# Twofold norms with one root in two expert layers, and a scale and shift moved into ScalarE's turned copy

**Profile.** One profiled execution on the slowest core, in us unless ns is written; L12 is line 12 of the kernel. 1 busy time (PEld: TensorE's weight loads), 2 busy tenths in 40 slices (PEclk: granted clock), 3 DMA queues, 4 the chain that ended last, 5 costly groups with the idle time before them and its releaser, 6 DMA issues. The chain is left out here.

```text
span 1358.7 us, 18577 instructions
## 1 busy us (share of the span) xinstructions
PE 894.4 (66%) x6838; PEld 592.0 (44%) x6840; DVE 854.7 (63%) x1896; ACT 499.8 (37%) x1064; POOL 166.0 (12%) x198
## 2 busy tenths in 40 slices
PE   3775786793667766465657767867648576755547
PEld 1233355572255344364433443745435452444435
DVE  6874545726643769977478635646455456798775
ACT  1642131151412248754335312121414131786532
POOL 0441001020420000000106200010114100000010
PEclk7895896985786888555779658978859768965558
DMA  6000000000000000000000000000000000000000
GB/s 209 1 1 0 1 1 1 1 2 1 0 1 1 1 1 0 1 0 1 1 6 0 1 1 0 1 1 2 2 1 0 1 0 1 0 1 1 1 0 6
DMA packets 3004, 8.59 MB, mean 6 GB/s; under 512 B 1593, under 2 KB 1593, under 8 KB 2721
## 3 DMA queue, kind: packets, MB, share of 16 engines
q1 hardware_dynamic: 2914, 7.41, 1.8%
HBM read 7.08 MB, written 0.34 MB: 5 GB/s over the span
## 5 line engine op out<-in xcount | busy, mean ns | idle before, releaser
L457 PE MATMUL banks<-p_embed,xn 82*64 82x82 f32 x112 | 21.1, 344 | 126.6 <-DVE xn L425 126.6
L2406 PE MATMUL banks<-attn_diag,attn_e 82*82 82x82 f32 x512 | 66.8, 309 | 41.1 <-DVE attn_z L2648 22.3
L2406 PEld LDWEIGHTS banks<-attn_diag,attn_e 82*82 82x82 f32 x512 | 61.3, 220 | 54.2 <-issue 31.8
L2420 PE MATMUL banks<-attn_frac,attn_vals 82*64 82x82 f32 x512 | 42.5, 349 | 59.0 <-DVE attn_frac L2683 59.0
L437 POOL TENSOR_TENSOR ffn_sums<-ffn_sums,neg_half 82x4 f32<-82x4 f32 x28 | 27.7, 1005 | 425.9 <-DVE ffn_sums L422 425.9
L1651 ACT ACTIVATE ffn_probs<-banks 82x984 f32<-82x984 f32 x40 | 37.3, 982 | 100.9 <-PE banks L1540 100.9
L457 PEld LDWEIGHTS banks<-p_embed,xn 82*64 82x64 f32 x112 | 12.7, 159 | 133.5 <-DVE xn L425 133.5
L537 POOL TENSOR_TENSOR mamba_drive<-mamba_spread_b,mamba_dtx 128x328 f32<-128x328 f32 x64 | 57.2, 901 | 70.4 <-DVE mamba_dtx L761 36.2
L2420 PEld LDWEIGHTS banks<-attn_frac,attn_vals 82*64 82x64 f32 x512 | 35.9, 225 | 66.4 <-DVE attn_frac L2683 33.2
L825 DVE TENSOR_TENSOR_SCAN mamba_state<-banks,mamba_drive 128x328 f32<-128x328 f32 x64 | 53.4, 834 | 14.3 <-issue 7.2
L1583 DVE TENSOR_REDUCE ffn_maxima<-banks 82x4 f32<-82x328 f32 x80 | 47.9, 660 | 13.7 <-PE banks L1551 13.7
(11 more groups left out here) (433 smaller groups left out, 2417.1 us busy)
## 6 DMA issues: line engine op xcount, KB each, us to landing
p_rest<-p_rest_dram SPq DMA_DIRECT2D x1, 2474.0 KB
low<-p_low_rest_dram SPq DMA_DIRECT2D x1, 1524.5 KB
patches<-p_patches_dram SPq DMA_DIRECT2D x3, 288.0 KB, 3.8
p_pairs<-p_pairs_dram SPq DMA_DIRECT2D x1, 514.0 KB
p_scan<-p_scan_dram SPq DMA_DIRECT2D x1, 419.5 KB
p_narrow_rest<-p_narrow_rest_dram SPq DMA_DIRECT2D x1, 381.0 KB
h<-p_text_dram SPq DMA_DIRECT2D x2, 164.0 KB
out_dram<-h SPq DMA_DIRECT2D x4, 82.0 KB
```

The source lines that it names most:

```text
L457: last = pe.transpose(w.psum[bank][0:f, u * TP:(u + 1) * TP], src[:, u, :], w.ident[0:TP, 0:TP])
L2406: last = pe.matmul(ps[4 + par][0:TP, (2 * c + t) * TP:(2 * c + t + 1) * TP], e[:, i, par, c, t * TP:(t + 1) * TP], diag[:, j % 2, 2 * par ...
L2420: last = pe.matmul(ps[6 + tile % 2][par * D:(par + 1) * D, 0:TP], vals[:, 2 * (tile // 2) + t, hd * D:(hd + 1) * D], frac[:, j % STEPS, pa ...
```

**Timings so far.**

- median of three runs: 1360.59 us (1359.35 to 1365.64)
- the profiled execution, its own time: 1360.61 us
- its span, first to last instruction: 1358.7 us
- busy: PE, DVE, ACT, POOL: 894.4, 854.7, 499.8, 166.0 us
- mean granted clock of TensorE: 0.741 of full

**Reference program.**

```
h = h + L1_ffn(_layernorm(h))      # "ffn1" in the kernel
h = h + L2_ffn(_layernorm(h))      # "ffn2"
h = h + L3_ffn(_layernorm(h))      # "ffn3"

_layernorm(x) = (x - mean) / sqrt(var + 1e-5)

# L3_ffn begins with a second layer norm of what it is given
xn = (x - mu) * rsqrt(var + 1e-5) * gamma + beta
logits = xn @ Wr + br              # then top 2 of 8 experts

# L2_ffn begins with a root-mean-square norm of what it is given
h2 = x * rsqrt(mean(x * x) + 1e-6) * ln1_w
q, k, v = ...                      # x itself is used again: x = x + attention

# L1_ffn ends with a small two-layer net between two layer norms over 16-wide heads
n = layernorm(mixed, ln_g, ln_b)           # eps 1e-8, gain and bias per head column
mid = relu(n @ fc1 + b1); out = mid @ fc2 + b2
f = layernorm(masked(out) + n, fnorm_g, fnorm_b)
gate = softmax(f @ fgate.T); result = f * gate
```

**Patch.** In ffn3 `normalize` gets `again=1e-5`: from the one sum of squares it makes v (1 + 1e-5) + 1e-10 where it made v + 1e-5, and the root of that is the factor of both norms together. The second `normalize` and its two roots on GpSimd are gone, and the one multiply raises `xn_ready`.

In ffn2 a new function, `squared_rows`, does sums, mean and squares (the first half of what `normalize` did, which calls it too). Then VectorE makes two statistics from the sum of squares, `twice` for both norms together and `sums` for the first alone; GpSimd takes four roots, those of `twice` ahead; VectorE multiplies the centred tiles by the first into `rn`, which raises `turn_in`, and behind that by the second in place, which gives `w.xn`.

In ffn1 the multiply by the root raises `t_in` itself. Gain and bias are applied twice: by ScalarE in the copy of the turned tiles (there a column's gain is one value per partition: two new operands, `f1_ln_gb` and `f1_fn_gb`, of 64 partitions by 2, appended in the middle of the blob `rest`), and by VectorE into a new tile `f_g`, which the mask, the residual and the last products read.

```
-def normalize(dve, steps, groups, eps, var_ready, rstd_ready, base, centre=True, ready=None):
-
-
+def normalize(dve, steps, groups, eps, var_ready, rstd_ready, base, centre=True, ready=None, again=0.0):
+
+    squared_rows(dve, steps, [t[0:4] for t in groups], centre)
+    f, back = groups[0][0].shape[2], len(groups) - 1
+    for i, (src, dst, squares, sums) in enumerate(groups):
+        wait_back(steps, dve, back - i)
+        dve.tensor_scalar(sums, sums, (1.0 + again) / f, eps * again if again else eps, ALU.mult, ALU.add
+                          ).then_inc(var_ready, 1)
+    for i, (src, dst, squares, sums) in enumerate(groups):
+        dve.wait_ge(rstd_ready, base + i + 1)
+        ins = dve.tensor_tensor(dst, dst if centre else src, wide(sums, f), ALU.mult)
+        if ready is None:
+            steps.did(ins)
+        else:
+            ins.then_inc(ready, 1)
+
+
+def squared_rows(dve, steps, groups, centre=True):
...
-            for i in range(2):
-                roots(pool, w, [s for s, in per_group(sums)], var_ready, rstd_ready, i * GROUPS)
+            roots(pool, w, [s for s, in per_group(sums)], var_ready, rstd_ready, 0)
...
-            normalize(dve, v_step, per_group(w.h, w.xn, squares, sums), 1e-5, var_ready, rstd_ready, 0)
-            v_step.wait(dve)
-            normalize(dve, v_step, per_group(w.xn, w.xn, squares, sums), 1e-5, var_ready, rstd_ready, GROUPS,
-                      ready=xn_ready)
+            normalize(dve, v_step, per_group(w.h, w.xn, squares, sums), 1e-5, var_ready, rstd_ready, 0, ready=xn_ready,
+                      again=1e-5)
...
-                    act.activation(w.xT[0:D, g, :], ps[g][0:D, 0:COLS], ACT.Copy).then_inc(t_ready, 1)
+                    if i == 1:
+                        act.activation(w.xT[0:D, g, :], ps[g][0:D, 0:COLS], ACT.Copy).then_inc(t_ready, 1)
+                    else:
+                        gain = (w.f1_ln_gb, w.f1_fn_gb)[i // 2]
+                        act.activation(w.xT[0:D, g, :], ps[g][0:D, 0:COLS], ACT.Identity, scale=gain[:, 0:1],
+                                       bias=gain[:, 1:2]).then_inc(t_ready, 1)
...
-                    v_step.did(dve.tensor_tensor(rows4(dst, g), rows4(dst, g), wide(total(g), 16), ALU.mult))
-                for vec, op in ((gain, ALU.mult), (bias, ALU.add)):
-                    for g in range(GROUPS):
-                        wait_back(v_step, dve, GROUPS - 1)
-                        v_step.did(dve.tensor_tensor(rows4(dst, g), rows4(dst, g), each(vec[:, :], R), op))
-                v_step.wait(dve)
-
-            heads_norm(mixed, f_n, 1, w.f1_ln_g, w.f1_ln_b)
-            for g in range(GROUPS):
-                dve.tensor_scalar(tiles(f_nz, g), tiles(f_n, g), 0.0, None, ALU.not_equal).then_inc(t_in, 1)
-            dve.wait_ge(t_in, GROUPS)
+                    dve.tensor_tensor(rows4(dst, g), rows4(dst, g), wide(total(g), 16), ALU.mult).then_inc(t_in, 1)
+                dve.wait_ge(t_in, 2 * (i - 1) * GROUPS + GROUPS)
+                for g in range(GROUPS):
+                    v_step.did(dve.tensor_tensor(rows4(end, g), rows4(dst, g), each(gain[:, :], R), ALU.mult))
+                for g in range(GROUPS):
+                    wait_back(v_step, dve, GROUPS - 1)
+                    v_step.did(dve.tensor_tensor(rows4(end, g), rows4(end, g), each(bias[:, :], R), ALU.add))
+
+            heads_norm(mixed, f_n, f_g, 1, w.f1_ln_g, w.f1_ln_b)
+            for g in range(GROUPS):
+                wait_back(v_step, dve, GROUPS - 1)
+                v_step.did(dve.tensor_scalar(tiles(f_nz, g), tiles(f_g, g), 0.0, None, ALU.not_equal))
+            v_step.wait(dve)
...
-            heads_norm(mixed, mixed, 2, w.f1_fn_g, w.f1_fn_b)
-            for g in range(GROUPS):
-                dve.sem_inc(t_in, 1)
+            heads_norm(mixed, mixed, f_g, 2, w.f1_fn_g, w.f1_fn_b)
...
-            for i in range(3):
-                roots(pool, w, [s for s, in per_group(sums)], var_ready, rstd_ready, i * GROUPS)
+            for i, stat in enumerate((twice, sums, sums)):
+                roots(pool, w, [s for s, in per_group(stat)], var_ready, rstd_ready, i * GROUPS)
...
-            def rms(i):
-                normalize(dve, v_step, per_group(w.xn, rn, squares, sums), 1e-6, var_ready, rstd_ready, i * GROUPS,
-                          centre=False, ready=turn_in)
-
-            normalize(dve, v_step, per_group(w.h, w.xn, squares, sums), 1e-5, var_ready, rstd_ready, 0)
-            v_step.wait(dve)
-            rms(1)
+            both = per_group(w.h, w.xn, squares, sums, rn, twice)
+            squared_rows(dve, v_step, [t[0:4] for t in both])
+            for g, (_, _, _, total_sq, _, scale) in enumerate(both):
+                wait_back(v_step, dve, GROUPS - 1 - g)
+                dve.tensor_scalar(scale, total_sq, (1.0 + 1e-6) / D, 1e-5 * 1e-6, ALU.mult, ALU.add).then_inc(var_ready, 1)
+            for _, _, _, total_sq, _, _ in both:
+                dve.tensor_scalar(total_sq, total_sq, 1.0 / D, 1e-5, ALU.mult, ALU.add).then_inc(var_ready, 1)
+            for g, (_, centred, _, _, scaled, scale) in enumerate(both):
+                dve.wait_ge(rstd_ready, g + 1)
+                dve.tensor_tensor(scaled, centred, wide(scale, D), ALU.mult).then_inc(turn_in, 1)
+            for g, (_, centred, _, root, _, _) in enumerate(both):
+                dve.wait_ge(rstd_ready, GROUPS + g + 1)
+                v_step.did(dve.tensor_tensor(centred, centred, wide(root, D), ALU.mult))
...
+    for name, key in (("f1_ln_gb", "ln"), ("f1_fn_gb", "fnorm")):
+        v[name] = np.stack([np.tile(x[f"L1_ffn_{key}_{part}"].reshape(-1), 4) for part in "gb"], 1)
```

More of the change, by code:

```diff
@@ L85 @@
              ("f1_gate_b", 16, (1,)), ("f1_ln_g", TP, (16,)), ("f1_ln_b", TP, (16,)), ("f1_fn_g", TP, (16,)),
-             ("f1_fn_b", TP, (16,)), ("a2_Wq", 128, (4, D)), ("a2_woT", 128, (4, D)), ("f2_ln1", D, (1,)),
+             ("f1_fn_b", TP, (16,)), ("f1_ln_gb", D, (2,)), ("f1_fn_gb", D, (2,)), ("a2_Wq", 128, (4, D)), ("a2_woT", 128, (4, D)), ("f2_ln1", D, (1,)),
              ("f2_ln2", 2 * D, (1,)), ("f2_w13", 128, (HID2,)), ("f2_w2T", 128, (len(CHUNKS2), D)), ("a3_bo", 1, (D,)),
@@ L198, in allocate @@
     w.f1_fn_b = t["f1_fn_b"]
+    w.f1_ln_gb = t["f1_ln_gb"]
+    w.f1_fn_gb = t["f1_fn_gb"]
     w.a2_Wq = t["a2_Wq"]
@@ L419, in normalize @@
         steps.did(dve.tensor_reduce(sums, squares, X, ALU.add))
-    for i, (src, dst, squares, sums) in enumerate(groups):
-        wait_back(steps, dve, back - i)
-        dve.tensor_scalar(sums, sums, 1.0 / f, eps, ALU.mult, ALU.add).then_inc(var_ready, 1)
-    for i, (src, dst, squares, sums) in enumerate(groups):
-        dve.wait_ge(rstd_ready, base + i + 1)
-        ins = dve.tensor_tensor(dst, dst if centre else src, wide(sums, f), ALU.mult)
-        if ready is None:
-            steps.did(ins)
-        else:
-            ins.then_inc(ready, 1)
 def roots(pool, w, all_sums, var_ready, rstd_ready, base):
@@ L1686, in ffn1 @@
         f_n, f_nz, hx = sb("f_n", [TP, NT, D]), sb("f_nz", [TP, NT, D]), sb("hx", [TP, NT, D])
+        f_g = sb("f_g", [TP, NT, D])
         fg, fstat = sb("fg", [TP, NT, 4]), sb("fstat", [TP, NT])
@@ L1925, in _, with heads_norm @@
             v_step.wait(dve)
-            def heads_norm(src, dst, i, gain, bias):
+            def heads_norm(src, dst, end, i, gain, bias):
                 def total(g):
@@ L1974, in _ @@
                 wait_back(v_step, dve, GROUPS - 1)
-                v_step.did(dve.tensor_tensor(tiles(mixed, g), tiles(mixed, g), tiles(f_n, g), ALU.add))
+                v_step.did(dve.tensor_tensor(tiles(mixed, g), tiles(mixed, g), tiles(f_g, g), ALU.add))
             v_step.wait(dve)
-            heads_norm(mixed, mixed, 2, w.f1_fn_g, w.f1_fn_b)
-            for g in range(GROUPS):
-                dve.sem_inc(t_in, 1)
+            heads_norm(mixed, mixed, f_g, 2, w.f1_fn_g, w.f1_fn_b)
             for g in range(GROUPS):
@@ L1997, in _ @@
                 wait_back(v_step, dve, GROUPS - 1)
-                v_step.did(dve.tensor_tensor(rows4(mixed, g), rows4(mixed, g), wide(tiles(fg, g).rearrange(
+                v_step.did(dve.tensor_tensor(rows4(f_g, g), rows4(f_g, g), wide(tiles(fg, g).rearrange(
                     "p u n -> p (u n)"), 16), ALU.mult))
@@ L2001, in _ @@
                 wait_back(v_step, dve, GROUPS - 1)
-                v_step.did(dve.tensor_tensor(tiles(w.h, g), tiles(w.h, g), tiles(mixed, g), ALU.add))
+                v_step.did(dve.tensor_tensor(tiles(w.h, g), tiles(w.h, g), tiles(f_g, g), ALU.add))
             v_step.wait(dve)
@@ L2015, in ffn2 @@
         sb, sem, sems = layer_memory(nc, ctx, w, f"ffn2_{w.p}")
-        squares, sums = sb("squares", [TP, NT, D]), sb("sums", [TP, NT])
+        squares, sums, twice = sb("squares", [TP, NT, D]), sb("sums", [TP, NT]), sb("twice", [TP, NT])
         rn = sb("rn", [TP, NT, D])
@@ L2227, in _ @@
             v_step.wait(dve)
-            rms(2)
```

(2 more changed lines are left out.)

**After the run.** The edit saved 1.7% of the run time.

| | before | changed |
|---|---|---|
| median of four runs each, on one chip | 1363.12 us (1359.35 to 1366.25) | 1340.31 us (1336.49 to 1342.35) |
| the profiled execution: own time, span | 1360.61, 1358.7 us | 1339.74, 1337.8 us |
| mean granted clock | 0.741 | 0.746 |

The ratio of the changed kernel to the one before is 0.9834 (95% interval 0.9813 to 0.9856), 19.6 to 25.4 us of 1360.6 less. The forecast was 1335.1 us, with 1330 to 1341 as its range.

What follows compares the result with a forecast made beforehand. Bound by serial norm chains in which one engine works at a time. Per pass 1.815 + 1.555 + 4.04 + 5.36 = 12.77 us, both passes 25.54, off 1360.61: 1335.07, said as 1335.1 us; range 1330 to 1341.

Steps and rivals of the forecast that it cites:

- a held-up `rn`: ffn2: second multiply into `rn` waits for the third root, 0.99 us later; 1 us of it widened the range.
- ffn1: Both norms: TensorE starts 2.00 and 1.74 us earlier, less 0.185 each for ScalarE's copy: 1.815 and 1.555 us a pass.
- the cover: ffn1: VectorE's idle time left after its moved steps, before the results it takes: 0.65 and 1.0 us.
- The rival by which the moved work lies bare: ffn1: VectorE's moved steps come late and results wait, losing up to 7.5 us: 1342.6 us. Chance 0.04.
- ffn2: Multiply into `rn` replaces that into `xn`, 4.04 us earlier a pass; the added work costs nothing.
- The cover of the rotary product: ffn2: the last multiply into `xn` ends 1.1 us before the first rotary product would begin, so costs nothing.
- GpSimd's added roots: ffn2: rival that they delay the second multiply into `rn` by 0.99 us: 1337.1 us. Chance 0.10.
- ffn3: One norm's multiply raises `xn_ready` 5.36 us earlier in each pass; everything behind moves as one.
- I take no difference: TensorE's clock rise set to zero effect; ffn3's hidden matmuls priced at 2.6 us less to 6.4 more a pass.
- the third rival: TensorE's clock rises later in one or more layers, 6 to 18 us in sum: 1341 to 1353 us. Chance 0.05.
- Theory A: Posed after measuring: shorter ffn2 (4.1 us) shifts attn3 against the clock's moves, which alone makes attn3's second fall to half clock.
- C: Posed after measuring: attn3's length varies by chance from one execution to the next.

Runs made afterwards that it cites:

- the first nine experiments: ffn3, ffn2, ffn1 or blob changed alone; changed and before kernels with delay; changed with ffn3 constant matmuls, with roots reordered, with delay plus matmuls: 1330.37 to 1369.85 us.
- the last kernel: Changed kernel plus two-multiply delay ending ffn2, ten constant matmuls in ffn3, 24 and 12 in ffn1: median 1332.53 us, ratio 0.9802.

**Why the prediction came out as it did.**

The time (1340.31) lies in the range, 5.2 us above the forecast. The two profiled spans differ by 20.9 us, the sum said 25.54. The range held it partly by luck: its upper end was made of the runs' spread and of a held-up `rn`, and neither is what was missing from the sum.

- **ffn1** right: 3.3 us a pass, forecast 3.37. The copies take 620 ns (forecast 622), the cover is 0.80 and 1.04 us (0.65 and 1.0). The rival by which the moved work lies bare is out.
- **ffn2** right: TensorE's start after the layer's came from 395.15 - 386.64 = 8.51 to 387.34 - 382.87 = 4.47, so 4.04 as forecast; the layer is 4.20 and 4.06 shorter. The cover of the rotary product is 1.17 us, forecast 1.1.
- **GpSimd's added roots** hold nothing up: the second multiply into `rn` (387.84) and the first into `xn` lie inside the second pair of roots and take 0.42 us, the pair 1.98. The lock between VectorE and GpSimd that the Trainium skill states (page "SBUF — State Buffer", section "SBUF: two separate sides") does not show in the four-root stretch either, as far as GpSimd's rough records go. That the order of the roots counts, the run with the first norm's ahead shows: TensorE 1.96 us later.
- **ffn3** right for the chain, 5.35 us of 5.36, and 0.2 us (first pass) and 0.6 (second) too much for the layer, since the hidden matmuls take 12.00 us. In the second pass they account for 0.3 of the 0.6; the other 0.3 stays open.
- **The step that was mis-sized is "I take no difference"**, the clock term set to zero. Measured, it is +4.2 us in attn3 and +0.9 in ffn3 (as the layers' difference from the forecast), which with ffn2's -0.2 and small rests makes up the 4.6 us by which the spans miss the sum. The text looked for this term in the layers of the change, above all in the hidden matmuls; it came in a layer that has no line of the change. It is of the kind of the third rival, a clock that is late in layers behind, at less than the 6 us that this rival began with. Nor is it a price of matmuls at half clock alone, as the text reckoned: most of attn3's 2.1 us a pass came in the rounds behind the dip, where ScalarE set the pace.
- **Two readings** were off, and no term rests on them: between the root and the turn in ffn1 stand eight steps of VectorE, not nine; and in ffn2 the clock was full from 399.1 to 405.9 us only, not from 400 on, and the earlier trace rows do not show that stretch.

Theory A holds: 0.8 us of delay takes the dip away in the changed kernel, and a delay alone makes it in before. C fails for the first nine experiments: in every trace of them, and of before and changed, attn3 is either 163.7 to 163.8 or 165.8 to 165.9 us long, and the same in both passes. Which one goes with the length of ffn2: 95.9 to 96.1 and 92.4 to 92.5 give the short one, 91.7 to 92.0, 95.1 to 95.4 and 98.5 to 98.7 the long one. Its length alone is not enough, though: in the last kernel's first pass 96.11 went with 166.44. The Trainium skill (page "TensorE: Matmul & The Clock Gate", section "What's actually happening") says that the gate's window runs freely and does not begin with the kernel, so that the same kernel can meet it at another point in another run. The last kernel's two groups of times, 10 us apart, and attn1's two lengths agree with that, though no run shows the window itself. From ffn2 on it was otherwise in the first nine: the clock's moves stood in step with the work. Its first fall in attn1 came anywhere from 1.6 us before to 1.3 us after that layer's start, but in ffn2 always 2.05 to 2.24 us after (3.7 in the last kernel's first pass). So work and clock come into step between these two layers; how is not shown.

**What to carry to other kernels.**

A norm that TensorE waits for is serial, and here what was cut from its chain came off TensorE's start one to one, with each moved step given the idle time that covers it; that part was forecast to 0.1 or 0.2 us from a timeline. What comes off the layer can still differ by what the clock does behind it: for 5.36 us ffn3 gave 4.7 to 6.1. But a shorter stage also moves all later work against the clock, and an untouched stage behind it can gain or lose microseconds: compare the lengths of all stages and their granted clock, before putting a missing gain down to the change itself, and look behind a dip too for an engine that it has put behind. Where a dip lies behind a stage, a short delay ahead of it or constants' matmuls during the norm are worth a trial, one at a time and with several runs, since neither is sure to hold its place after the next edit.
